# Batch statistics of the last block's hidden channels, from products of its inputs

**Profile.** One profiled execution on the slowest core, in us unless ns is written; L12 is line 12 of the kernel. 1 busy time (PEld: TensorE's weight loads), 2 busy tenths in 40 slices (PEclk: granted clock), 3 DMA queues, 4 the chain that ended last, 5 costly groups with the idle time before them and its releaser, 6 DMA issues. The chain is left out here.

```text
span 2744.2 us, 53367 instructions
## 1 busy us (share of the span) xinstructions
PE 2379.5 (87%) x15666; PEld 2012.6 (73%) x15666; DVE 1917.3 (70%) x4067; ACT 1207.3 (44%) x1760; POOL 1367.2 (50%) x1211
## 2 busy tenths in 40 slices
PE   3778930989996999999999999999995999999945
PEld 0222210657774999999999999999995899999944
DVE  4898986876665676667666677667663688888843
ACT  3664533347771333333333333333331666666622
POOL 1775610646672444554445544455444466666720
PEclk9898955999997999999999999999997999999965
DMA  9441828002126000000000000000001455555458
GB/s 200 119 125 49 319 48 167 3 23 76 69 77 251 10 18 13 14 18 18 18 11 16 18 18 16 11 16 14 14 10 34 143 166 167 166 167 166 142 184 306
DMA packets 89037, 234.50 MB, mean 85 GB/s; under 512 B 20770, under 2 KB 21798, under 8 KB 87905
## 3 DMA queue, kind: packets, MB, share of 16 engines
q1 hardware_dynamic: 60896, 168.09, 20.2%
q10 hardware_dynamic: 10752, 33.04, 3.8%
q0 software_dynamic: 17280, 32.32, 3.3%
HBM read 135.26 MB, written 94.93 MB: 84 GB/s over the span
## 5 line engine op out<-in xcount | busy, mean ns | idle before, releaser
L847 ACT ACTIVATE pt<-ps 128x512 f32<-128x512 f32 x512 | 299.6, 596 | 483.5 <-PE ps L926 469.1
L1127 PE MATMUL ps<-va,pt 128*128 128x129 f32 x4096 | 498.1, 274 | 0.0
L1961 POOL DMA_INDIRECT slots_x<-xg,sslot x248 | 246.0, 992 | 489.0 <-DVE sslot L1710 367.3
L1127 PEld LDWEIGHTS ps<-va,pt 128*128 128x128 f32 x4096 | 480.7, 191 | 3.5
L1987 POOL DMA_INDIRECT y_tok<-ye,ids x284 | 284.4, 1002 | 188.9 <-DVE ye L1790 86.7
L1646 DVE TENSOR_REDUCE nmax<-ps 128x1 f32<-128x1024 f32 x256 | 305.7, 1215 | 14.6 <-PE ps L1138 11.8
L924 PE MATMUL ps<-qt,xt 128*128 128x256 f32 x1024 | 296.4, 289 | 1.5 <-DVE qt L1718 1.4
L926 PE MATMUL ps<-qt,xt 128*128 128x256 f32 x1024 | 289.1, 282 | 0.0
L925 PE MATMUL ps<-qt,xt 128*128 128x256 f32 x1024 | 289.1, 282 | 0.0
L898 ACT ACTIVATE hm<-ps,wr 128x512 f32<-128x512 f32 x284 | 193.6, 688 | 168.1 <-PE ps L926 167.9
L1238 PE MATMUL ps<-w_sb,hm 128*128 128x128 f32 x2272 | 265.2, 276 | 0.0
(11 more groups left out here) (331 smaller groups left out, 5455.6 us busy)
## 6 DMA issues: line engine op xcount, KB each, us to landing
wr<-in_w_rows SPq DMA_DIRECT2D x71, 578.0 KB, 3.7
slots_x<-p SPq DMA_DIRECT2D x81, 288.0 KB, 2.2
xe<-slots_x SPq DMA_DIRECT2D x71, 288.0 KB
xin<-in_x SPq DMA_DIRECT2D x32, 512.0 KB, 3.2
y_tok<-zeros SPq DMA_DIRECT2D x64, 256.0 KB, 2.1
hm<-y_tok SPq DMA_DIRECT2D x32, 512.0 KB, 4.7
out<-ot ACTq DMA_DIRECT2D x32, 512.0 KB, 4.7
xc<-in_x SPq DMA_DIRECT2D x48, 256.0 KB, 5.6
```

The costliest lines, as they stand in the source:

```text
L847: nc.scalar.activation(pt[:, qq % 2, 2 * kp:2 * kp + 2, :], ps[:, 4 + kp % 2, :].rearrange("p (k n) -> p k n", k=2), ACT.Exp).then_inc(exp ...
L1127: ins = mm(ps[:, 6 + q % 2, 0:C + 1], pt[:, q // 2 % 2, k, q % 2 * P:(q % 2 + 1) * P], va[:, k, :], start=(k == 0), stop=(k == TILES - 1))
L1961: g.indirect_dma_start(slots_x, bass.IndirectOffsetOnAxis(sslot[:, k:k + 1], 0), rows_of(b)[:, k, :], None, bounds_check=SLOTS - 1, oob_is ...
```

**Timings so far.**

| what | value |
|---|---|
| time, median of 3 runs | 2746.21 us (2743.91 to 2748.57) |
| the profiled execution | 2745.98 us, span 2744.2 us |
| TensorE matmul busy | 2379.5 us (87% of the span) |
| TensorE weight load busy | 2012.6 us (73%) |
| VectorE busy | 1917.3 us (70%) |
| ScalarE busy | 1207.3 us (44%) |
| GpSimd busy | 1367.2 us (50%) |
| 490 to 582 us: TensorE, VectorE, ScalarE, GpSimd busy | 92.0, 84.9, 28.1, 56.5 us |
| 582 to 590 us: the same | 0.0, 6.8, 1.4, 0.0 us |

**Computes.**

```python
def bn(x):
    m = x.mean(axis=(0, 2, 3), keepdims=True)
    v = ((x - m) ** 2).mean(axis=(0, 2, 3), keepdims=True)
    return (x - m) * lax.rsqrt(v + EPS)
...
x_att = jnp.concatenate([xa1, xa2, xa3, xa4], axis=1)
return x + conv(jax.nn.relu(bn(conv(x_att, mlp_w1))), mlp_w2)
```

**Change tried.** The mean of a hidden channel is the weight column times the mean of the inputs, and its mean square is w' G w, with G the 128x128 matrix of mean products of the inputs. The first pass now makes G. TensorE transposes the four 128x128 tiles of a chunk into one PSUM bank, ScalarE copies the bank to `gx` (four buffers, each tile with a 129th column of ones), and three chunks later TensorE multiplies each tile by itself, 128x129 in plain float32, all into one accumulator. VectorE scales the result to `gram`, two matmuls make `gram` times mlp1 and the means, VectorE multiplies by mlp1, and a matmul against a column of ones sums to the mean squares. The loop over chunks is written out 64 times on TensorE. The second pass is as it was, but for the counts of its semaphores.

```diff
--- before.py
+++ after.py
@@ -243,6 +243,9 @@
         xap_scope = ExitStack()
         xap = sb("xap", [P, 3, 2, N512], F32R, xap_scope)
         xap_scope.close()
+        gx_scope = ExitStack()
+        gx = sb("gx", [P, 4, TILES // 2, C + 1], scope=gx_scope)
+        gx_scope.close()
         x2 = cs("x2", [P, 2, HW])
         x4p = cs("x4p", [P, BG * HP * HP])
         x4u = x2[:, :, :].rearrange("p k n -> p (k n)")
@@ -264,7 +267,8 @@
         tmp = scratch[:, :].rearrange("p (k n) -> p k n", k=2)
         sigw = x3[:, :]
         gc = scratch[:, 0:2 * XM * 33]
-        bn_m = scratch[:, 0:12 * CHUNKS].rearrange("p (k n) -> p k n", k=2)
+        gram = scratch[:, 0:C + 1]
+        prod = scratch[:, 256:256 + MLP]
         bn_pa = cs("bn_pa", [P, CHUNKS * 6])
         bn_la = cs("bn_la", [64, B * 6])
         pa1s = cs("pa1s", [3 * DS, P], F32R)
@@ -315,7 +319,8 @@
         mlp1_ld, mlp1_hi, mlp1_lo, mlp2_ld = sem("mlp1_ld"), sem("mlp1_hi"), sem("mlp1_lo"), sem("mlp2_ld")
         mlp2_hi, mlp2_lo, hsp_hi, hsp_lo = sem("mlp2_hi"), sem("mlp2_lo"), sem("hsp_hi"), sem("hsp_lo")
         xap_hi, xap_lo = sem("xap_hi"), sem("xap_lo")
-        ms_full, ms_free = sem("ms_full"), sem("ms_free")
+        gt_full, gx_ready, gx_free, gram_ready, prod_ready, m_full = (sem(n) for n in (
+            "gt_full", "gx_ready", "gx_free", "gram_ready", "prod_ready", "m_full"))
         h_full, h_relu = sem("h_full"), sem("h_relu")
         xin_ld = [sem(f"xin_ld{k}") for k in range(2)]
         conv_full, sum_ready = sem("conv_full"), sem("sum_ready")
@@ -788,10 +793,11 @@
             act.wait_ge(xa3_st, 64 * 4)
 
             with act.Fori(0, CHUNKS // 4) as i:
-                for s in range(3):
-                    act.wait_ge(ms_full, i * 8 + 2 * s + 2)
+                for s in range(4):
+                    act.wait_ge(gt_full, i * 4 + s + 1)
+                    act.wait_ge(gx_free, i * 4 + s + 1)
                     act.sem_inc(act_chain, 1)
-                    copy(xap[:, s, 0, :], res[:, bass.ds(i * (4 * N512) + s * N512, N512)]).then_inc(xap_hi, 1)
+                    copy(gx[:, s, :, 0:C], bank(s).rearrange("p (t c) -> p t c", c=C)).then_inc(gx_ready, 1)
             act.wait_ge(mlp2_ld, 16)
             copy(mlp2p[:, 0, :], mlp2[:, :]).then_inc(mlp2_hi, 1)
 
@@ -1032,18 +1038,38 @@
                 return three(bk, lambda h: mlp1p[:, h, half * P:(half + 1) * P], lambda h: xap[:, s, h, :], True, True)
 
 
-            with pe.Fori(0, CHUNKS // 4) as i:
-                for s in range(4):
-                    if s < 3:
-                        pe.wait_ge(xap_lo, i * 3 + s + 1)
-                    for half in range(2):
-                        pe.wait_ge(ms_free, i * 8 + 2 * s + half + 1)
-                        o = bank(2 * (s % 2) + half)
-                        if s < 3:
-                            ins = hidden_half(s, half, o)
-                        else:
-                            ins = mm(o, mlp1[:, half * P:(half + 1) * P], res[:, bass.ts(i * 4 + s, N512)], start=True, stop=True)
-                        ins.then_inc(ms_full, 1)
+            def chunk_in(n, s):
+
+                pe.wait_ge(gx_ready, n + 1)
+                for t in range(4):
+                    ins = nc.tensor.transpose(bank(s)[:, t * P:(t + 1) * P], res[:, n * N512 + t * P:n * N512 + (t + 1) * P], ident)
+                ins.then_inc(gt_full, 1)
+
+            def products(n, s, first=False, last=False):
+
+                pe.wait_ge(gx_ready, n + 5)
+                for t in range(4):
+                    ins = mm(ps[:, 4, 0:C + 1], gx[:, s, t, 0:C], gx[:, s, t, :], start=first and t == 0, stop=last and t == 3)
+                ins.then_inc(gx_free, 1)
+
+            pe.wait_ge(xa1_ready, 2 + B)
+            pe.wait_ge(la_norm, B)
+            pe.wait_ge(xa4_st, 64 * 4)
+            pe.wait_ge(xa3_st, 64 * 4)
+            pe.wait_ge(gram_ready, 1)
+            for n in range(CHUNKS + 3):
+                if n >= 3:
+                    products(n - 3, (n - 3) % 4, first=n == 3, last=n == CHUNKS + 2)
+                if n < CHUNKS:
+                    chunk_in(n, n % 4)
+            pe.wait_ge(gram_ready, 2)
+            mm(ps[:, 5, 0:MLP], gram[:, 0:C], mlp1[:, :], start=True, stop=True).then_inc(m_full, 1)
+            for half in range(2):
+                mm(ps[:, 6, half:half + 1], mlp1[:, half * P:(half + 1) * P], gram[:, C:C + 1], start=True, stop=True)
+            pe.wait_ge(prod_ready, 1)
+            for half in range(2):
+                ins = mm(ps[:, 6, 2 + half:3 + half], prod[:, half * P:(half + 1) * P], gx[:, 0, 0, C:C + 1], start=True, stop=True)
+            ins.then_inc(m_full, 1)
             pe.wait_ge(m_scale, 1)
             pe.wait_ge(mlp2_lo, 1)
 
@@ -1053,7 +1079,7 @@
                         pe.wait_ge(h_relu, b * 2 + half - 1)
                     for c in range(2):
                         if half == 0:
-                            pe.wait_ge(xap_lo, b * 2 + (CHUNKS * 3 // 4 + c + 1))
+                            pe.wait_ge(xap_lo, b * 2 + (c + 1))
                         hidden_half(c, half, bank(2 * half + c)).then_inc(h_full, 1)
 
             def conv(b, p):
@@ -1309,8 +1335,8 @@
             v.memset(x2[64:96, :, HW - W:HW], 0.0).then_inc(x2_zero, 1)
             link(v.memset(wc[:, :], 0.0))
             dve.sem_inc(pa_free, 4)
-            dve.sem_inc(ms_free, 4)
-            dve.sem_inc(ms_full, 8)
+            dve.sem_inc(gx_ready, 4)
+            dve.sem_inc(gx_free, 4)
             dve.sem_inc(sum_ready, 1)
             dve.sem_inc(hsp_lo, 2)
             dve.sem_inc(k_free, 1)
@@ -1542,20 +1568,24 @@
                 dve.wait_ge(xa4_ready, n + 1)
 
 
-            with dve.Fori(0, CHUNKS // 2) as i:
-                for k in range(4):
-                    dve.wait_ge(ms_full, i * 4 + k + 9)
-                    v.bn_stats(bn_m[:, k % 2, bass.ts(i * 2 + k // 2, 6)], bank(k)).then_inc(ms_free, 1)
-            dve.wait_ge(ms_free, 4 + 2 * CHUNKS)
-            for h in range(2):
-                link(v.bn_aggr(mv[:, 4 + h, :], bn_m[:, h, :]))
+            dve.wait_ge(xa4_st, 64 * 4)
+            v.memset(gx[:, :, :, C:C + 1], 1.0).then_inc(gram_ready, 1)
+
+            dve.wait_ge(gx_free, 4 + CHUNKS)
+            ts_(gram[:, :], ps[:, 4, 0:C + 1], 1.0 / (B * HW), None, ALU.mult).then_inc(gram_ready, 1)
+            dve.wait_ge(m_full, 1)
+            tt(prod[:, :], ps[:, 5, 0:MLP], mlp1[:, :], ALU.mult).then_inc(prod_ready, 1)
+            dve.wait_ge(m_full, 2)
+            link(v.tensor_copy(mv[:, 4:6, 0], ps[:, 6, 0:2]))
+            link(tt(mv[:, 4:6, 1], mv[:, 4:6, 0], mv[:, 4:6, 0], ALU.mult))
+            link(tt(mv[:, 4:6, 1], ps[:, 6, 2:4], mv[:, 4:6, 1], ALU.subtract))
             spread(mv[:, 4:6, 1], 4, n=2)
             bn_scale(mv[:, 4:6, 0], 4, mlp_scale[:, 0:2], mlp_scale[:, 2:4], n=2).then_inc(m_scale, 1)
 
             def image_low(b):
 
                 for c in range(2):
-                    dve.wait_ge(xap_hi, b * 2 + (CHUNKS * 3 // 4 + c + 1))
+                    dve.wait_ge(xap_hi, b * 2 + (c + 1))
                     tt(xap[:, c, 1, :], res[:, bass.ts(b * 2 + c, N512)], f32(xap[:, c, 0, :]), ALU.subtract).then_inc(xap_lo, 1)
 
             def residual(b, p, loads):
@@ -1905,15 +1935,6 @@
                     gated(i * 2 + p, p)
             link.leave(B // 2)
 
-            with pool.Fori(0, CHUNKS // 4) as i:
-                link.loop(i, 3)
-                for s in range(3):
-                    n = i * 4 + s
-                    pool.wait_ge(xap_hi, i * 3 + s + 1)
-                    link.alone()
-                    g.tensor_tensor(xap[:, s, 1, :], res[:, bass.ts(n, N512)], f32(xap[:, s, 0, :]), ALU.subtract).then_inc(xap_lo, 1)
-            link.leave(CHUNKS // 4)
-
             with pool.Fori(0, B // 2) as i:
                 link.loop(i, 4)
                 for p in range(2):
```

**Effect.** The kernel needs nearly the same time, 0.35% less.

| | before | after |
|---|---|---|
| time, median of 14 runs each | 2745.86 us (2743.13 to 2750.17) | 2735.84 us (2733.53 to 2740.57) |
| ratio of after to before, 95% interval | | 0.9965 (0.9957 to 0.9974) |
| the profiled execution, its span | 2745.98, 2744.2 us | 2734.73, 2732.9 us |

The account below looks back on a forecast made before the run. TensorE was taken to bound the statistics stage, with nothing overlapping. Savings of about 9.5 us in the stage, 2 at the head and 1.5 at the tail sum to 13 us: 2733 us, range 2726 to 2741 with 8 chances in 10.

Parts of the forecast that it names:

- The stage: TensorE's statistics pass: 1.33 us a chunk, 88 us for 64 chunks including the slow-clock start, saving about 9.5 us.
- The head and the tail: Before TensorE's first matmul only a memset, 2 us less; after its last, a 3.2 us relay replaces 4.7, 1.5 less.
- The slower way: Statistics stage: two waits per chunk each leave a 0.24 us bubble, 128 making 31 us, kernel 2764 us; slower given 0.05.
- Later stages just move earlier: Everything after the statistics stage: claimed to shift earlier unchanged, so the whole 13 us saving reaches the end.

**Why the prediction came out right in its range, and where one step of it missed.**

The prediction said 2733 us, 13 us less, in a range of 2726 to 2741; measured was 2735.84 us, 10.0 us less. The main cause of the outcome is the one that it named: the pass for the statistics was bound by TensorE and still is, and TensorE has less to do in it, 88.0 us instead of 97.5.

**The stage: right.** It was said that a chunk would fall from about 1.5 us to 1.33, by adding up the distances of starts of the same two shapes elsewhere in the kernel, and the stage from 97.5 to 88 us. Measured were 1.33 us and 88.0. That the stage came out to the tenth is luck in part: it holds TensorE's first microseconds at the lower clock, and they made the stage 1.2 us shorter in the trace of a kernel with the same stage (92.3 us against 93.5 from the last store to the second pass). With every product made twice the stage grew by 57.0 us, 0.22 us for each of 256 products, so the chunk holds no waiting. That VectorE went from 85 to 3 us and GpSimd from 56 to 0 in the stage bought nothing: they had followed TensorE.

**The head and the tail: right, 2.0 and 1.9 us for 2 and 1.5.** The copy and subtraction ahead of the first matmul are replaced by a memset; the 4.7 us that statistics and aggregation took from the last matmul to the variance give way to a relay that takes 2.8 us from the last product (571.20 less 568.38).

**The slower way, bubbles at two waits per chunk: did not occur.** None shows in the timeline. It would have been 31 us, priced by 0.24 us that the weight load of the kernel before stands idle ahead of a wait. That was a misreading: the same 0.24 us stands where it waits for nothing, as in this line of its timeline

```profile
492.42 0.19 PEld L1045 LDWEIGHTS ps<-res,mlp_sb 128*128 128x128 f32 x1 [0.24 <-issue]
```

and the matmul beside it was busy without a gap, 92.0 of 92 us.

**"Later stages just move earlier": wrong, and this is the step that failed.** Head, stage and tail together saved 13.4 us, and the end came 10.0 us earlier. Attention, whose code is the same, takes 1211.8 us instead of 1209.7. Its loop runs on all engines, and VectorE pauses right behind each jump back, with nothing in the profile to wait for: 3.0 us a turn before, 3.7 after. That is late enough for TensorE to wait 4.2 us in 13 places for a bank that VectorE frees. The cause is the place of that loop: the change made VectorE's program shorter, and the loop begins at instruction 823 instead of 837. With 16 increments of an unused semaphore added to the changed kernel, in a pause of VectorE, the time in attention is 1209.7 us again and the kernel takes 2731.57 us, 14.5 us less than before. With 256 of them the pause stays at 3.6 us. The pause is a fetch of instructions: in each of the 13 pauses packets of instructions arrive, two of 8 KB in the changed kernel and one in the kernel before. With 240 increments in the kernel before none arrives, the pause is 0.2 us, and in attention that queue carries 6 packets instead of 71.

The Trainium skill bears on this: its page "Runtime: NRT & Kernel Launch", section "Instruction fetch mechanics", states that instructions are refilled in blocks of 256 and that a taken branch to a block that is not held stalls the engine for a fetch. The runs agree on the branch: a pause without a releaser at each jump, and packets of instructions that come and go with it. On the blocks they agree less far. A shift of 256 changed nothing, which a block of 128 would allow too, and the packets on that queue carry 8 KB each, 65 of them for 13 jumps, where the page has blocks of 16 KiB.

**What stays open.** Of the 3.4 us between 13.4 and 10.0, attention accounts for 2.1. The other 1.3 us are within the scatter of the stretches that DMA leads: from trace to trace the last store landed at 480.1 to 484.9 us where nothing ahead of it had been changed, and the stretch after attention took 652 to 659 us. A test whether the lost part goes with any shift of the stage said no: the kernel before with statistics from half its chunks was 51.3 us faster for a stage 50.4 us shorter. The longer pause goes with a second packet of instructions that starts within it and not before it; that this makes its 0.7 us was not tested. Nor is it shown why the kernel before with 240 increments, its loop beginning at instruction 1077, does not fetch the loop anew, while the changed kernel with 256 does, at 1079.

**What to carry to other kernels.**

When an engine is full in a stage, price the new work by the distance of starts of the same shape elsewhere in the trace, not by the length of a record; here that gave the time of a chunk to a hundredth of a microsecond. The load that left the other engines was worth nothing by itself here. A change that lengthens or shortens an engine's program also moves every loop behind it: compare the pauses put down to "issue" at the head of the later loops, and if one has grown, a few empty instructions in a pause of that engine may take more back than they cost.

**What the runs showed of the hardware.**

- Sixteen increments of an unused semaphore, in a pause of VectorE of 88 us, shortened a pause 400 us and more later from 3.7 to 2.9 us in all 13 turns of a loop.
- The pause of 3 to 4 us at the head of VectorE's loop is mostly hidden behind TensorE's queued work: 3.0 us of it cost attention nothing, and the next 0.7 cost 0.16 us a turn on average (2.1 us in 13).
- These pauses hold fetches of instructions: two packets of 8 KB started in each of the 13 pauses of 3.7 us, one in each of 2.9 to 3.0 us, none where the pause was 0.2 us. The pause went with the place of the loop: begun at instruction 823 or 1079 it paused 3.6 to 3.7 us, at 837 or 839 2.9 to 3.0 us, at 1077 0.2 us.
- TensorE comes out of a pause of 60 us at the 1.2 GHz level (a granted clock of 0.50), and how long it stays there differs from run to run: the mean granted clock of its first ten microseconds was 0.67 to 0.82, which moves this stage by 1.2 to 1.5 us.
- A plain float32 matmul of 128x129 costs 0.22 us in sequence at the full clock (two records), and its 128x128 transpose 0.11 us (one record).
